# Five channel tiles of a fused Mamba-2 and mixture-of-experts layer projected from fp16 halves instead of float32, with the work around them reordered

### What does this kernel compute?

```python
xn = _layernorm(x)
zxbcdt = xn @ W_in.T                       # z: 512 columns, xBC: 640, dt: 4
dt = softplus(dt + dt_bias)
xBC = silu(causal_conv4(xBC) + b_conv)     # x, B, C
Y = ssd(x * dt, -exp(A_log) * dt, B, C)    # decays within a sequence
g = (Y + x * D) * silu(z)
s = (g * rsqrt(mean(g * g) + EPS) * norm_w) @ W_out.T

scores = softmax(xn @ wg)
gate_vals, idx = top_k(scores, 2)          # normalised to a sum of 1
pos = cumsum(one_hot(idx)) - 1             # slot in its expert, dropped from 256 on
h = gelu(disp @ fc1_w + fc1_b)             # disp: 8 experts x 256 slots
eo = h @ fc2_w + fc2_b
moe = sum(gate * eo[idx, pos])
out = x + s * silu(moe)
```

### What was edited?

The x projections are formed from three products of fp16 halves. The halves of the weights come from a scale that is found beside those of the experts' weights (`squares` and what follows it get one more column), and those of the rows are the ones stored for the gather, turned by eight DMA transposes. Only three x projections are now issued ahead of `fc1(0)`, two behind it, and five within step 0. In the dispatch chain the top expert is found from the logits less their maximum, the gates are formed later, and the one-hot rows are written ahead of the first scales. The first y moves from step 1 to step 2, three SiLUs of the convolution and the scaling of `wout` into step 2.

```diff
+        win16 = w2[:, 2, :, :].rearrange("p f c -> p (f c)").bitcast(F16)[:, 0:PARTS * KD * CTILES * P]...
+        xn16_t = x_sb[:, :, :].rearrange("p t c -> p (t c)").bitcast(F16)...
@@ sync
+            for i in range(2):
+                half = slice(i * HALF, (i + 1) * HALF)
+                sp.wait_ge(xn_split, (i + 1) * HALF)
+                sp.dma_start(xn_v[:, half, :], xh[:, half, :, :]...).then_inc(xn_stored, 16)
+                for t in range(i * HALF, (i + 1) * HALF):
+                    sp.dma_start(xn16_t[:, :, :, t * P:(t + 1) * P].rearrange("p a k s -> p (a k) s"),
+                                 xh[:, t, :, :].rearrange("p a c -> p (a c)"), transpose=True
+                                 ).then_inc(xn_turned[i], 16)
...
             sp.wait_ge(w1_split, 1)
             load_w1(2)
+            load_w2(1)
             sp.wait_ge(decay_t_ready, 1)
             sp.dma_start(decay_dram, decay_t[:, :]).then_inc(decay_stored, 16)
-            sp.wait_ge(decay_stored, 16)
-            load_decays(0)
             turn_slots(1)
             sp.wait_ge(w1_split, 2)
             load_w1(3)
+            sp.wait_ge(decay_stored, 16)
+            load_decays(0)
...
@@ scalar
+            act.wait_ge(win_loaded[1], 16)
+            A.activation(win16[:, 0, :, :], win[:, :, DI:DI + CTILES * P], ACT.Square, accum_out=squares[:, 0:1]
+                         ).then_inc(win_squared, 1)
             square_w1(0)
-            square_w1(1)
...
             A.activation(decay..., ACT.Exp).then_inc(decay_ready, 1)
-            for j in range(5):
+            square_w1(1)
+            for j in range(6):
                 silu_z(j)
-            first_tap(0)
-            silu_z(5)
             high_w1(0)
-            first_tap(1)
-            first_tap(2)
+            silu_z(6)
             high_w1(1)
-            silu_z(6)
             silu_z(7)
+            A.activation(nothing[:, 1:2], nothing[:, 0:1], ACT.Gelu)
             for j in range(3):
-                conv_silu(j)
-                first_tap(j + 3)
+                first_tap(j)
...
@@ vector, dispatch chain
+            r(V.scalar_tensor_tensor(key[:, :, :], lg[:, :, :], 0.0, preferred, ALU.is_equal, ALU.mult))
...
+            def one_hot(first, end):
+                for q in range(first, end):
+                    V.tensor_scalar(onehot[:, q, :], slot_no[:, :], pos[:, q:q + 1], None, ALU.is_equal
+                                    ).then_inc(onehot_ready, 1)
...
+            def split_win():
+                wide = win[:, :, DI:DI + CTILES * P]
...
+                V.tensor_scalar(win16[:, 0, :, :], wide, to_half[:, 0:1], None, ALU.mult).then_inc(win_high, 1)
+                V.tensor_scalar(taps[:, :], chan[:, 0:CTILES * TAPS], fc1_back[:, 0:1], None, ALU.mult
+                                ).then_inc(taps_ready, 1)
+                dve.wait_ge(win_high, 1)
+                V.scalar_tensor_tensor(win16[:, 1, :, :], wide, to_half[:, 0:1], win16[:, 0, :, :],
+                                       ALU.mult, ALU.subtract).then_inc(win_split, 1)
...
             V.tensor_scalar(gather_i[:, :, :], ...).then_inc(gathers_known, 1)
+            first_scales()
+            split_win()
             dve.wait_ge(decay_psum, 1)
             V.tensor_copy(decay_t[:, :], TURNED).then_inc(decay_t_ready, 1)
-            convolve([1])
-            convolve([2])
             low_w1(0)
...
+            turn_first_slots()
+            convolve([0])
+            convolve([1])
             low_w1(1)
-            convolve([4])
-            for j in (5, 6, 7):
+            for j in (2, 3, 4):
                 convolve([j])
...
@@ tensor
+            def project_x(j):
+                m, n = X[j]
+                pe.wait_ge(win_split, 1)
+                pe.wait_ge(xn_turned[n], 16 * HALF)
+                if j < 3:
+                    pe.wait_ge(z_ready, j + 1)
+                else:
+                    pe.wait_ge(conv_ready, j - 2)
+                for k in range(KD):
+                    for a, b in PRODUCTS:
+                        last = T.matmul(bank[X_BANK[j % 3]][:, :], win16[:, a, k, m * P:(m + 1) * P],
+                                        xn16_t[:, b, k, n * SPAN:(n + 1) * SPAN], ...)
+                last.then_inc(proj_psum, 1)
...
             transposes(0)
-            project("z", 0)
-            project("z", 1)
+            project_z(0)
             transposes(1).then_inc(small_psum, 1)
-            for j in (2, 3, 4):
-                project("z", j)
+            project_z(1)
+            project_z(2)
             place_products()
+            for j in (3, 4, 5):
+                project_z(j)
             first_squares()
-            project("z", 5)
-            for j in range(3):
-                project("x", j)
             table_products()
+            project_z(6)
             turn_decays()
-            project("z", 6)
-            project("z", 7)
-            project("x", 3)
-            project("x", 4)
-            project("x", 5)
+            project_z(7)
+            project_x(0)
+            project_x(1)
             turn_first_slots()
-            project("x", 6)
+            project_x(2)
             fc1(0, range(FT))
-            project("x", 7)
+            project_x(3)
+            project_x(4)
             for e in range(E):
...
                 if e == 0:
-                    for j in (8, 9):
-                        project("x", j)
-                if e in (3, 5):
-                    mixed(e // 2)
+                    project_x(5)
+                    project_x(6)
+                if e in (2, 3, 5):
+                    mixed((e - 1) // 2)
                 fc2(e, 0)
+                if e == 0:
+                    project_x(7)
                 fc2(e, 1)
-                if e % 2 == 0:
+                if e == 0:
+                    project_x(8)
+                    project_x(9)
+                if e in (1, 2, 4, 6):
                     channels(e // 2)
-                if e == 1:
-                    mixed(0)
```

More of the change, by code:

```diff
@@ L142, in layer @@
         back_gate = sb("back_gate", [P, CH, EXPERTS])
[L143 to L146, removed]
+        sums = sb("sums", [P, EXPERTS + 1])
+        exps = sb("exps", [P, EXPERTS + 1])
+        to_half = sb("to_half", [P, EXPERTS + 1])
+        fc1_back = sb("fc1_back", [P, EXPERTS + 1])
         eo = sb("eo", [P, 2, CH, DM])
@@ L199, in layer @@
         xn_stored = sem("xn_stored")
+        xn_turned = [sem(f"xn_turned{i}") for i in range(2)]
+        win_squared = sem("win_squared")
+        win_high = sem("win_high")
+        win_split = sem("win_split")
+        b1_blank = sem("b1_blank")
         xn_t_psum = sem("xn_t_psum")
@@ L305, in layer @@
         X_BANK = [5, 6, 7]
-        PROJ = ([("z", j) for j in range(6)] + [("x", 0), ("x", 1), ("x", 2), ("z", 6), ("z", 7)]
-                + [("x", j) for j in range(3, NX)])
-        WARM_UP = 14
+        PROJ = [("z", j) for j in range(HT * SPANS)] + [("x", j) for j in range(NX)]
+        WARM_UP = 16
         TRANSPOSED, FC1_BANKS, CB_BANK, Y_BANKS = 0, [1, 2, 3, 4], 5, [6, 7]
-        S_BANKS = [Y_BANKS, [TRANSPOSED, TRANSPOSED], [3, 4], Y_BANKS]
+        S_BANKS = [[TRANSPOSED, TRANSPOSED], [TRANSPOSED, TRANSPOSED], [3, 4], Y_BANKS]
         NB1 = len(FC1_BANKS)
-        FIRST_SUMS = bank[3][:, TILES * NSMALL:TILES * NSMALL + 2]
+        FIRST_SUMS = bank[3][:, TILES * NSMALL:TILES * NSMALL + 3]
         ROW_SUMS = bank[CB_BANK][:, SEQ + P:SEQ + P + TILES]
-        B1_TOTALS = bank[3][:, TILES * NSMALL + 2:TILES * NSMALL + 2 + EXPERTS]
+        B1_TOTALS = bank[3][:, TILES * NSMALL + 3:TILES * NSMALL + 4 + EXPERTS]
         TURNED = bank[3][0:TILES * HEADS, P:2 * P]
@@ L364, in _ @@
             load_w1(1)
+            for r in range(2):
+                sp.wait_ge(xn_ready[r], HALF)
+            for i in range(2):
+                half = slice(i * HALF, (i + 1) * HALF)
+                sp.wait_ge(xn_split, (i + 1) * HALF)
+                sp.dma_start(xn_v[:, half, :], xh[:, half, :, :].rearrange("p t a c -> p t (a c)")
+                             ).then_inc(xn_stored, 16)
+                for t in range(i * HALF, (i + 1) * HALF):
+                    sp.dma_start(xn16_t[:, :, :, t * P:(t + 1) * P].rearrange("p a k s -> p (a k) s"),
+                                 xh[:, t, :, :].rearrange("p a c -> p (a c)"), transpose=True
+                                 ).then_inc(xn_turned[i], 16)
             sp.wait_ge(zeros_ready, 1)
@@ L386, in _ @@
             load_w1(3)
+            sp.wait_ge(decay_stored, 16)
+            load_decays(0)
+            sp.dma_start(wout[:, :, :], w_out_t.rearrange("(h p) d -> p h d", p=P)).then_inc(wout_loaded, 16)
             for e in range(E):
-                if e + 2 < E:
+                if e == 0:
+                    turn_slots(2)
+                    turn_slots(3)
+                elif 2 <= e and e + 2 < E:
                     turn_slots(e + 2)
@@ L589, in _, with scale_wout @@
```

(153 more changed lines are left out.)

129 lines of the change are left out of this document (56 added, 73 removed).

### What does the profiler show before the change?

How to read it: one execution, slowest core, us unless ns; L and a number is a source line. 1 busy time by engine, 2 the same in 40 slices (tenths; PEclk the granted TensorE clock), 3 DMA queues, 4 the chain that set the end, 5 groups by cost and what they waited for, 6 DMA issues and landing times.

```text
span 184.6 us, 3117 instructions
## 1 busy us (share of the span) xinstructions
PE 176.7 (96%) x1089; PEld 141.2 (76%) x1089; DVE 131.9 (71%) x323; ACT 127.7 (69%) x216; POOL 65.2 (35%) x70
## 2 busy tenths in 40 slices
PE   6899999998999999999999999999999999999991
PEld 6875554544866789889888898898899888889780
DVE  0760799999992699139963519799956889896674
ACT  2342997879996789998991799479799467071150
POOL 7297000385344008007505605450370240336050
PEclk9969999999999999999999999999999999999999
DMA  4899998038594118994998991799291290042555
GB/s 156 277 417 408 375 357 285 19 114 290 166 291 114 32 28 274 249 189 137 341 179 292 296 169 37 256 302 186 56 290 26 44 235 4 2 56 28 137 172 178
DMA packets 30543, 34.44 MB, mean 187 GB/s; under 512 B 9688, under 2 KB 26560, under 8 KB 30528
## 3 DMA queue, kind: packets, MB, share of 16 engines
q1 hardware_dynamic: 26592, 29.78, 53.7%
q0 software_dynamic: 3072, 4.14, 13.8%
q10 hardware_dynamic: 864, 0.33, 0.8%
HBM read 26.94 MB, written 5.26 MB: 174 GB/s over the span
## 4 chain that ended last, share of the span: by engine, by line
PE 62%; DVE 17%; DMA 12%; issue 4%; ACT 2%; SPq 2%; POOL 0%; POOLq 0%; DVEq 0%
PE bank L1272 23%; PE bank L1247 19%; PE bank L1172 5%; DVE conv L948 4%; DMA decay_rows<-decay_t 3%; PE bank L1304 3%; PE bank L1268 3%; DMA w<-moe_rows 3%; DMA x_sb<-x 2%; DMA slots_t<-slots 2%; DMA moe_rows<-eo,row_i 2%; PE bank L1317 2%; DVE hid L962 2%; PE bank L1295 2%; PE bank L1305 1%
## 5 line engine op out<-in xcount | busy, mean ns | idle before, releaser
L487 POOL DMA_INDIRECT moe_rows<-eo,row_i x16 | 28.1, 1754 | 47.2 <-DVE eo L1031 44.2
L1247 PE MATMUL bank<-slots_t,w1s 128*128 128x256 f16 x384 | 44.3, 273 | 0.2 <-DMA slots_t<-slots 0.2
L1272 PE MATMUL bank<-w,hid 128*128 128x256 f32 x192 | 42.7, 380 | 0.0
L1247 PEld LDWEIGHTS bank<-slots_t,w1s 128*128 128x128 f16 x384 | 37.3, 99 | 6.3 <-DMA slots_t<-slots 1.1
L614 ACT ACTIVATE hid<-bank,b,fc_back 128x256 f32<-128x256 f32 x64 | 34.0, 574 | 10.6 <-PE bank L1247 7.9
L1272 PEld LDWEIGHTS bank<-w,hid 128*128 128x128 f32 x192 | 36.1, 190 | 5.2 <-issue 0.5
L466 POOL DMA_INDIRECT slots<-xn_rows,gather_i x16 | 22.4, 1398 | 47.8 <-DMA slots_t<-slots 33.3
L1172 PE MATMUL bank<-xn_t,win 128*128 128x512 f32 x72 | 33.8, 619 | 0.6 <-DVE conv L948 0.6
L948 DVE SCALAR_TENSOR_TENSOR conv<-bank,taps,conv 128x510 f32<-128x510 f32 (+2 forms) x30 | 21.7, 743 | 5.8 <-ACT conv L574 5.1
L1172 PEld LDWEIGHTS bank<-xn_t,win 128*128 128x128 f32 x72 | 13.8, 200 | 15.5 <-issue 15.5
L933 DVE SCALAR_TENSOR_TENSOR w1s<-w,to_half,w1s 128x2048 f16<-128x2048 f32 x8 | 18.8, 2346 | 3.8 <-ACT w1s L549 3.8
(11 more groups left out here) (195 smaller groups left out, 240.5 us busy)
## 6 DMA issues: line engine op xcount, KB each, us to landing
w<-fc_w SPq DMA_DIRECT2D x16, 1024.0 KB, 6.8
decays<-decay_rows SPq DMA_DIRECT2D x4, 512.0 KB, 5.1
x_sb<-x SPq DMA_DIRECT2D x2, 512.0 KB, 5.7
moe_rows<-eo SPq DMA_DIRECT2D x2, 512.0 KB, 12.4
b<-fc_b SPq DMA_DIRECT2D x8, 128.0 KB, 8.7
xn_rows<-xh SPq DMA_DIRECT2D x2, 512.0 KB, 7.3
w<-x SPq DMA_DIRECT2D x1, 1024.0 KB, 5.6
w<-moe_rows SPq DMA_DIRECT2D x4, 256.0 KB, 3.9
```

The costliest lines, as they stand in the source:

```text
L487: G.indirect_dma_start(out=moe_dram, out_offset=bass.IndirectOffsetOnAxis(ap=row_i[:, h, e:e + 1].bitcast(U32), axis=0), in_=eo[:, u, h, : ...
L1247: last = T.matmul(dst, w1s[:, e % 2, a, k, f * P:(f + 1) * P], slots_t[:, e % 2, b, k, :], start=(k == 0 and (a, b) == PRODUCTS[0]), stop= ...
L1272: last = T.matmul(dst, hid[:, e % 2, f, rows], w2[:, e % 3, f, :], start=(f == 0), stop=(f == FT - 1))
```

### How fast was the old version?

| what | value |
|---|---|
| time, median of 3 runs | 184.98 us (184.85 to 185.9) |
| the profiled execution's own time | 186.12 us |
| span of its trace | 184.6 us |
| PE (TensorE matmul) busy | 176.7 us, 96% |
| DVE (VectorE) busy | 131.9 us, 71% |
| ACT (ScalarE) busy | 127.7 us, 69% |
| POOL (GpSimd) busy | 65.2 us, 35% |
| HBM read and written | 26.94 MB and 5.26 MB |
| mean granted TensorE clock | 0.991 |

### What was expected?

The prediction took TensorE to bound the kernel nearly everywhere, busy 176.7 of 184.6 us. It summed 185.0 - 4.3 (cheaper x projections) + 1.0 (new gaps) = 181.7 us, range 180.0 to 184.0, with 0.77 for faster by over 1%.

### What happened to the run time?

Slower: a run takes 0.89% more time than it did.

The changed kernel takes 186.54 us (median of 7 executions, 185.78 to 187.56), the kernel before 184.86 us beside it. The ratio is 1.0089, 95% interval 1.0053 to 1.0125: slower by about 1.7 us. The ratios here leave disturbed executions out, the medians do not.

A forecast was written before the change was run, and what follows sets the result against it.

The forecast's parts named there:

- The saving of the fp16 products: On TensorE, six fp16 products of 512 columns take 1.31 us per x projection against 1.75, saving 0.43 us each.
- The gather indices: In the dispatch chain, the indices come at about 28.5 us instead of 33.94; by itself this pays little.
- The two terms named for them: Ahead of the gather indices: logits some 2 us earlier, and a tap group of 2.31 us off the path.
- The split of the x weights: Two passes of at most 1.5 us each, done near 32 us, about when TensorE asks for x0.
- I charge 1 us for new gaps: Loss of 1 us for new TensorE gaps opened by the new order, added to the sum.
- the 4.3 us of cheaper products: TensorE's total saving over ten x projections, at 0.43 us each.
- the three places named: New gaps at z6 behind the fourth SiLU, fc1(1) for its turned rows, step 2 with two table loads of 1.28 us.
- that just fits: From fc1(0) on, VectorE's ten tap groups, 23 us, fit beside 27 us of TensorE work.
- The rival that was named: Late DMA transposes and split; VectorE taps hold x5 to x9 and fc1(2) some 5 us: 186 us; slower by over 1%, 0.06.
- The slow stretch at the start: TensorE's slower stretch, 2.6 us for a projection, stays on z and gives nothing back.

### Why was the prediction wrong?

It forecast 181.7 us, 3.3 us less than before, and the kernel took 186.54 us, outside the range of 180.0 to 184.0 and slower than the kernel before (184.86).

**The main cause.** In the new order the three VectorE taps of x5 stand ahead of the scales of expert 2, and x5 itself now comes behind `fc1(1)`. That ties the scales to ScalarE's tap, which follows the eight GELUs of expert 1, and holds back everything on ScalarE up to the GELUs of expert 2, which `fc1(2)` waits for. With these scales put ahead of the taps, and nothing else altered, the changed kernel took 184.31 us instead of 186.54. These 2.2 us exceed the whole slowdown of 1.7 us.

In the kernel before, the scales of this step stood ahead of both tap groups in it, but ScalarE was no earlier for that. Its rows of VectorE, ScalarE and TensorE:

```profile
55.88 0.21 DVE L883 TENSOR_SCALAR sums<-bank,b_total 128x1 f32<-128x1 f32 x1
...
62.20 1.99 ACT L549 ACTIVATE w1s<-w,to_half 128x2048 f16<-128x2048 f32 x1
...
71.98 0.55 ACT L614 ACTIVATE hid<-bank,b,fc_back 128x256 f32<-128x256 f32 x1
```

```profile
70.11 5.40 PE L1247 MATMUL bank<-slots_t,w1s 128*128 128x256 f16 x48
```

Its first GELU of expert 2 came at 71.98 us and TensorE began `fc1(2)` at 70.11 us, without a wait. In the changed kernel that GELU came at 70.86 us, 1.1 us earlier, while TensorE was ready for `fc1(2)` at 66.87 us (67.44 less a wait of 0.57), 3.2 us earlier: its products were cheaper, and `channels(0)` had moved behind `fc2(1)`. So ScalarE's chain did not become later; TensorE's work no longer hid it, and the place of the scales kept it from following: with the scales moved the GELU came at 67.53 us, and the wait in `fc1(2)` fell from 1.23 to 0.21 us. ScalarE had little slack there: it was busy 25.1 of the 29.8 us from its first GELU of expert 0 to its first of expert 2.

**The second cause.** The eight DMA transposes of xn hold the queue of loads 1.6 us each, from 13.4 to 26.8 us. So the clearing of the expert sums and w2 of expert 0 move beside the gathers of the first rows. With the clearing and w2 of expert 0 issued between the two halves of the transposes and w2 of expert 1 later, on top of the first repair, the time fell from 184.31 to 182.81 us, and TensorE's wait for the first slots, 1.23 us with the first repair alone, was gone. With 4 MB of loads held back until the rows of expert 1 were turned it was also gone, though that kernel took 191.12 us, because w1 of expert 2 then came too late.

**What held.** The saving of the fp16 products was put at 0.43 us for each projection. Two take 2.76 us with the pipeline's tail, 2.59 us by the chain of waits, so 1.30 each against 1.75, and TensorE's busy time fell by 3.6 us. (The working was a little off: six products of twice 0.114 us are 1.36 us, not 1.31.) The gather indices were put at about 28.5 us and were there at 28.0. The two terms named for them, some 2 us and 2.31, lead only to 29.6; the logits came 3.4 us earlier instead of 2 (16.20 against 19.61 us). The split of the x weights was put near 32 us and ended at 31.68.

**The step that failed** is "I charge 1 us for new gaps", the loss that was set against the 4.3 us of cheaper products. The new gaps are 5.6 us in the profiled execution (2.2 + 1.4 + 0.9 + 0.6 + 0.5), against 0.8 us of old ones that they replace. About 1 us of this is the execution's own: in the run with the scales moved, whose kernel is the same up to `fc1(1)`, the wait for the first slots was 1.23 us instead of 2.2. Of the three places named, z6 waited for nothing. Step 2 had no wait of over 0.3 us in `fc1(3)`. The turned rows of expert 1 cost nothing in the changed kernel's trace, and 1.0 us with the scales moved. The two that mattered, the gather and `fc1(2)`, were not in the sum. The range and the chances, 0.77 for faster, rested on this charge.

Behind it stands the step "that just fits" (VectorE's taps from `fc1(0)` on), which set VectorE's ten tap groups of 23 us against 27 us of TensorE work. As a sum it was right: from x5 to x9 TensorE waited for no tap, and VectorE idled 2.5 us before the taps of x5. But it left ScalarE out. VectorE and ScalarE take these instructions in a fixed order, and the scales stood behind a tap that was not there yet. Comparing busy times cannot show that; following the order of each engine's list through step 0 would have.

The rival that was named, late transposes and a late split with taps holding x5 to x9 and `fc1(2)`, came to the right size (186 us) by a partly wrong way, so that its figure is near is in part luck. The transposes themselves were in time and x5 to x9 waited for nothing; what was late is what stood behind the transposes in the queue, and what stood behind the taps on VectorE.

The slow stretch at the start, said to stay on z, is in the profiled execution of before but not of the changed kernel, whose clock fell later, after 2.2 us of idle TensorE. Five of the changed kernel's seven executions had a mean granted clock of 0.999 or 1.000 and still took 185.78 to 186.81 us, so the slowdown does not rest on it.

Of what is still missing against 181.7 us, 182.81 us with both repairs, the trace shows waits of 0.8 us for the rows of expert 1, 0.6 us for the split of the x weights and 0.5 us for the one-hot rows. Those were not tried apart, nor were the moves of `channels(0)` behind `fc2(1)` and of the first y into step 2.

### What carries over to other kernels?

When work moves into a loop step, write down each engine's list for that step and ask of every instruction what it now stands behind. A two-microsecond chain can hang on a handful of tiny instructions (the scales, 0.7 us in all) queued behind a tap that waits for another engine. A queue of DMA issues is such a list too: eight slow transposes at its head move every load behind them, here onto a gather that the next stage waits for. And removing one wait pays only if the next one in the row is not already as late. With the clearing and w2 of expert 0 put back ahead of the transposes the wait for the first slots went, but the one for the rows of expert 1 was 2.62 us, and the kernel was no faster (1.0107 of the time before). With the loads spread the second was 0.79 us, and 1.5 us were won on top of the first repair.

### What did the runs show of the hardware?

A gather by GpSimd is slowed by loads that another engine issued. With 2 MB of loads beside it the first slots were turned at 35.59 us in the run with the scales moved, whose gathers were issued from 28.75 us on; with the loads spread and the gathers issued from 28.79 us they were turned at 34.49 us, straight after x1. The Trainium skill, DMA: Bandwidth & Descriptors, section Issuing engines are not separate DMA queues, says that transfers started by different engines run on the same 16 DMA engines and interleave; the two runs agree.

Issuing one gather took GpSimd 1.00 us in many cases, but 2.1 us twice near the start of the changed kernel, whose GpSimd timeline is

```profile
28.90 1.31 POOL L483 DMA_INDIRECT slots<-xn_rows,gather_i  x1 [6.75 <-DVE gather_i L1006]
30.51 2.08 POOL L483 DMA_INDIRECT slots<-xn_rows,gather_i  x1 [0.30 <-issue]
32.90 2.13 POOL L483 DMA_INDIRECT slots<-xn_rows,gather_i  x1 [0.30 <-issue]
35.33 1.00 POOL L483 DMA_INDIRECT slots<-xn_rows,gather_i  x1 [0.30 <-issue]
```

The two slow ones ran beside VectorE's splits of weights into low halves (30.14 to 31.68 and 31.81 to 34.14 us), which read two operands from SBUF. The Trainium skill, GPSIMD Engine Reference, section Specifications, names VectorE instructions with two SBUF inputs as ones that contend with GpSimd; the times fit that, though no run was made to test it. The traces add when it counts. Each slow gather ended 0.9 us after the split that was running when it began (32.59 against 31.68 us, 35.03 against 34.14), and so did two of 2.64 and 2.94 us in the kernel before. One begun at 59.12 us in the run that put x2 ahead of the turning of the first slots, 0.25 us before a split, took 1.00 us, and so did the two at 38.51 and 39.81 us of the changed kernel beside taps, which read one operand from PSUM.

A broadcast load of 128 KB, issued behind some 6 MB of other loads, held the queue of loads 8.8 us (8.69 us in the kernel before), where the same load took 1.45 us to issue at 28.79 us in the changed kernel. This makes the order of issues matter even for small transfers.
